# Loads of x that also wait for the first layer of six chunks earlier, in an attention pooling kernel

### What does this kernel compute?

```python
def _L0_rec_ref(queries, user_behaviors, masks, w1, b1, w2, b2, w3, b3):
    B, L, twoD = user_behaviors.shape            # 2048, 200, 128
    q = jnp.broadcast_to(queries[:, None, :], (B, L, twoD))
    feats = jnp.concatenate([q, user_behaviors, q - user_behaviors, q * user_behaviors], axis=-1)
    h = jax.nn.sigmoid(jnp.einsum('blf,fh->blh', feats, w1) + b1)    # 80 units
    h = jax.nn.sigmoid(jnp.einsum('blh,hk->blk', h, w2) + b2)        # 40 units
    scores = jnp.einsum('blk,ko->blo', h, w3) + b3
    valid = (masks != 0)[:, :, None]
    scores = jnp.where(valid, scores, NEG_LARGE)
    attn = jax.nn.softmax(scores, axis=1)
    return jnp.sum(attn * user_behaviors, axis=1)
```

### Which lines change?

The load of chunk i, for i from 6 on, also waits until TensorE has done both halves of the first layer of chunk i - 6. Number, size, order and buffers of the loads stay as they are. The mask pieces are issued by the same engine in the same order, so those behind the loads of chunks 8 and 12 come behind these waits too.

```diff
@@ -16,6 +16,7 @@
 CHUNKS = USERS // CHUNK
 BLOCK = 16
 XBUF = 32
+AHEAD = 6
 WBUF = 4
 WIDE = 3
 
@@ -214,6 +215,9 @@
             sp.dma_start(early_sb[:, :], early).then_inc(in_early, 16)
 
             def load_x(i):
+                if i >= AHEAD:
+
+                    sp.wait_ge(z1_mm, 2 * (i - AHEAD + 1))
                 if i >= XBUF:
 
                     sp.wait_ge(pooled, (i - XBUF + 1) * CHUNK)
```

### What did one profiled run look like?

The page is one execution under the profiler, slowest core; times in us unless marked ns, Lnnn a source line. Parts: engine busy times, 40 slices in busy tenths (PEclk is TensorE's granted clock), DMA queues, the critical chain, the costliest instruction groups (busy, mean ns, idle before and its releaser), DMA issues.

```text
span 189.0 us, 9380 instructions; the slowest of 8 cores (183.4 to 189.0 us)
## 1 busy us (share of the span) xinstructions
PE 160.7 (85%) x3880; PEld 118.7 (63%) x3880; DVE 118.6 (63%) x614; ACT 122.7 (65%) x344; POOL 98.9 (52%) x130
## 2 busy tenths in 40 slices
PE   0569869477498899999999999999999999999393
PEld 0447549356366767776797768867766777777121
DVE  4451065194240465598558855795588887979996
ACT  3048777184448777878787778777887788785000
POOL 1947646363436666676676666666666766100000
PEclk9999999999969999999999999999999999999855
DMA  5999999999998016664766476530000000000000
GB/s 131 252 300 314 320 312 327 321 325 317 306 334 293 15 32 195 178 202 123 228 180 190 118 219 185 165 117 3 5 3 3 3 5 5 3 3 3 2 29 2
DMA packets 10265, 28.69 MB, mean 152 GB/s; under 512 B 1264, under 2 KB 1392, under 8 KB 10224
## 3 DMA queue, kind: packets, MB, share of 16 engines
q1 hardware_dynamic: 10224, 28.10, 48.4%
HBM read 27.96 MB, written 0.13 MB: 149 GB/s over the span
## 4 chain that ended last, share of the span: by engine, by line
PE 65%; DVE 20%; issue 8%; DMA 3%; ACT 2%; SPq 0%; ACTq 0%; DVEq 0%
PE bank L408 29%; PE bank L426 20%; PE bank L459 9%; DVE xs L371 7%; PE bank L442 6%; DVE part L354 4%; DVE rest L356 3%; DMA xs<-in_xT 3%; DVE masked L346 2%; DVE part L359 2%; DVE parts L364 2%; ACT e L297 1%; ACT t L288 1%; DVE e_recip L352 1%; DVE bias L318 0%
## 5 line engine op out<-in xcount | busy, mean ns | idle before, releaser
L288 ACT ACTIVATE t<-bank,bias 128x200 f32<-128x200 f32 x256 | 88.9, 429 | 26.1 <-PE bank L408 16.6
L371 DVE SCALAR_TENSOR_TENSOR xs<-xs,bank 128x200 f32<-128x200 f32 x256 | 79.3, 359 | 34.8 <-PE bank L459 34.6
L408 PE MATMUL bank<-xs,wx 128*32 128x200 f32 (+1 forms) x1536 | 85.5, 343 | 11.1 <-DMA xs<-in_xT 6.8
L259 POOL TENSOR_TENSOR wx<-wx_raw,w_xbc 128x320 f32<-128x320 f32 x63 | 54.9, 872 | 59.2 <-PE bank L408 58.8
L408 PEld LDWEIGHTS bank<-xs,wx 128*32 128x32 f32 (+1 forms) x1536 | 52.4, 107 | 25.0 <-issue 15.0
L426 PE MATMUL bank<-t,w_all 128*9 128x200 f32 (+1 forms) x1024 | 60.9, 338 | 6.6 <-issue 6.6
L459 PE MATMUL bank<-parts,user_sel 128*32 128x200 bf16 x1024 | 51.7, 261 | 7.4 <-DVE xs L371 3.2
L249 POOL TENSOR_TENSOR wx_raw<-early_sb 128x320 f32<-128x320 f32 x63 | 46.4, 736 | 3.9 <-DMA early_sb<-in_early 3.9
L459 PEld LDWEIGHTS bank<-parts,user_sel 128*32 128x32 bf16 x1024 | 31.1, 98 | 24.7 <-issue 10.0
L426 PEld LDWEIGHTS bank<-t,w_all 128*9 128x9 f32 (+1 forms) x1024 | 32.9, 102 | 14.2 <-issue 8.2
L276 ACT ACTIVATE t<-bank 128x400 f32<-128x400 f32 x64 | 32.8, 512 | 11.3 <-PE bank L426 11.0
(11 more groups left out here) (25 smaller groups left out, 15.3 us busy)
## 6 DMA issues: line engine op xcount, KB each, us to landing
xs<-in_xT SPq DMA_DIRECT2D x64, 400.0 KB, 12.1
valid_i<-in_masks SPq DMA_DIRECT2D x2, 400.0 KB, 16.6
later_sb<-in_later SPq DMA_DIRECT2D x1, 316.5 KB, 6.6
valid_i<-in_masks SPq DMA_DIRECT2D x1, 300.0 KB, 10.8
early_sb<-in_early SPq DMA_DIRECT2D x1, 288.0 KB, 3.5
out<-pooled_sb SPq DMA_DIRECT2D x1, 120.0 KB, 2.4
out<-pooled_sb SPq DMA_DIRECT2D x1, 8.0 KB, 1.5
```

The lines of the kernel that those rows point to most:

```text
L259: nc.gpsimd.tensor_tensor(wx[:, i % WBUF, :, :], wx_raw[:, i % 2, :, :], w_xbc[:, :].rearrange("p (a h) -> p a h", a=1).broadcast_to([128, ...
L288: last = nc.scalar.activation(t1[:, i % 2, j, :], z1_ps[n][:, m * L:(m + 1) * L], ACT.Tanh, bias=bias1[:, j, i:i + 1], scale=0.5)
L371: nc.vector.scalar_tensor_tensor(x_of(u), x_of(u), 1.0, wide_ps[q % WIDE][:, m * L:(m + 1) * L], ALU.mult, ALU.mult, accum_out=pooled_sb[: ...
L408: last = nc.tensor.matmul(z1_ps[n][at:at + units, m * L:(m + 1) * L], wx[:, i % WBUF, j, h:h + units], x_of(i * CHUNK + j), start=True, st ...
```

### How long did it take before?

| | |
|---|---|
| time, median of 2 runs | 191.75 us (190.88 to 192.62) |
| profiled execution, its own time | 191.07 us |
| its span on the slowest core (core 5) | 189.0 us |
| spans of the 8 cores | 183.4 to 189.0 us |
| TensorE busy | 160.7 us, 85% of the span |
| ScalarE, VectorE, GpSimd busy | 65%, 63%, 52% |
| chain that ended last | TensorE 65%, VectorE 20%, issue 8%, DMA 3% |
| loads of x | 64 of 400.0 KB, 12.1 us from issue to landing (median) |

### What happened to the run time?

Change in run time: -5.0%.

| | before | after |
|---|---|---|
| time, median | 192.56 us (10 runs, 190.81 to 195.28) | 182.78 us (11 runs, 181.26 to 184.37) |
| ratio, 95% interval | | 0.9502 [0.9457, 0.9548] |
| spans of the 8 cores | 183.4 to 189.0 us | 177.2 to 180.7 us |
| loads of x, issue to landing (median) | 12.1 us | 3.9 us |
| share of issue in the chain that ended last | 8% | 4% |

A forecast was written before the change was run, and what follows sets the result against it. TensorE was taken as the limit from 62 to 170 us, late instructions as its wait from 30 to 60 us. Of 11.4 us (9.9 issue, 1.5 clock) three quarters, written 8.7, off 191.75 gave 183.0 us, range 180.0 to 188.0.

The forecast's parts named there:

- TensorE's "issue" idle: From 30 to 60 us, instructions arrive late behind the deep queue of loads: 9.9 us in pieces up to 2.6 us.
- TensorE is the limit behind 60 us: From 62 to 170 us TensorE is busy 9.5 to 10 us in each 10, so an earlier arrival reaches the end.
- x doesn't run out: Six loads ahead are about 11 us of early steps, while a 400 KB load takes 1.3 us at 320 GB/s.
- loading would last until about 150 us: Loads go on until about 150 us, at a DMA share that was harmless to TensorE at 70 to 120 us.
- The clock term: First and second layer just after a stall took 2.00 + 1.19 us against 1.01 + 0.68 usual: another 1.5 us.

### Why was the prediction right?

**The main cause.** The prediction read TensorE's "issue" idle as instructions that come late behind a deep queue of loads, and so it was: the change takes away TensorE's waits for its next block of instructions. Before, 32 loads of x were sent without a wait, the 16 DMA engines were 97 to 99% busy from 13 to 60 us, and in that stretch TensorE stopped after every block of about 124 matmuls (256 instructions with weight loads and waits), for up to 2.6 us on the slowest core, and went on 1.2 to 1.6 us after the packet with the next block had landed. With at most six loads ahead of the first layer the DMA engines are at 0.54 to 0.78 from 20 us on, and TensorE's issue idle, in the mean of the eight cores, falls from 9.4 to 2.2 us. The time fell by 9.8 us, from 192.56 to 182.78 us (ratio 0.9502 [0.9457, 0.9548]). Two reversals show the cause. With the wait kept for the early loads alone, the backlog formed at 70 to 100 us, the pieces came there (8.6 us on the slowest core between 60 and 110 us), and the time was that of before (193.4 us, ratio 0.9969). And 20 loads that nothing reads, put into the kernel before at 133 us with eight in flight, made four pieces of up to 2.6 us in a stretch that had none and cost 8.9 us (201.39 against 192.48 us).

**What bounds the kernel.** The prediction said that TensorE is the limit behind 60 us, so that what is won before reaches the end. It did. On the slowest cores of the profiled executions TensorE had done 1,088 of its 3,880 matmuls by 60 us after and 874 before. The 214 more are worth 9.2 us at the 23.3 matmuls a us at which the kernel before did its last 3,006 in 129.0 us; the kernel after did its last 2,792 at 23.1 a us, which takes about 1 us of that back, and the span fell by 8.3 us, from 189.0 to 180.7 us.

**x doesn't run out.** The prediction set 11 us of steps against 1.3 us for a load. A load landed 3.9 us after its issue in place of 12.1, and the profile after shows no wait for x behind the first load. The forecast that loading would last until about 150 us held too.

**The size of the sum.** The prediction took three quarters of 9.9 us of issue and 1.5 us of lowered clock as won; it wrote 8.7 us, but three quarters of 11.4 are 8.6. Of the 9.9 us of issue in the first 70 us, 1.9 us are left on the slowest core, so 8.0 us came back there, more than three quarters, and in the mean of the cores 7.2 of 9.4 us. The longest pieces that stayed, 1.7 and 1.9 us on two other cores, begin at 17 us, where the first loads and the masks still kept the DMA engines at 0.98 or more. With twelve loads ahead the backlog lasted longer, 5.8 us of issue stayed in the mean of the cores and the time was 188.3 us, so what is not won depends on how soon the backlog of the start is worked off. That 183.0 forecast and 182.8 measured lie so close is partly luck: the kernel before took 192.56 us in ten runs and not the 191.75 of the two that the forecast started from, and the time fell by 9.8 us and not 8.7.

**The clock term missed on the slowest core.** The prediction counted on 1.5 us (three quarters of them) from the granted clock, which had fallen behind a stall: 0.75 from 50.89 to 57.66 us, with a first layer at 2.00 us against 1.01 and a second layer at 1.19 us against 0.68. That usual second layer is this piece of the chain before:

```profile
16.00 0.68 PE bank L426 x16
```

That stretch is gone, but the slowest core after was granted 0.81 from 20 to 30 us, between the levels of 1.2 and 2.4 GHz (2.4 GHz is 1.00), and its layers took longer there:

```profile
20.77 1.23 PE bank L412 x24
22.00 0.82 PE bank L430 x16
```

TensorE had been busy for 3.2 us of the 5 us from 10 to 15 us and for 4.2 us from 15 to 20 us. That alone doesn't decide it: core 3, busy for 5.1 of the 7 us from 13 to 20 us against 6.2 on the slowest core, kept 1.00. Six of the eight cores had a clock of 1.00 from 20 to 33 us. So this term was not won on the core that sets the time.

**What stays open.** The trace shows when a block's packet moves, not when it was asked for. With the DMA engines full it began 4.7 us after the first instruction of the block before, without loads 1.2 us after it; it isn't shown whether these 3.5 us pass behind the packets of the loads at a DMA engine or further down in the memory. It isn't the whole backlog: a load of x took 16.3 us to land between 20 and 60 us before. The Trainium skill ("DMA: Bandwidth & Descriptors", section "Queues, rings and completion order") says that an engine goes round its queues, one packet at a time; by that a block would wait for a packet or so of the loads and not for the backlog, which agrees with the 3.5 us beside the 16.3. Nor is it settled how much the full engines count and how much the depth. The same 20 unread loads cost 8.9 us with eight in flight at a share of 0.95 to 1.00, while with two in flight at 0.7 two executions stood at 193.93 and 191.58 us beside 192.48. With three loads of x in flight, a share of 0.82 to 0.97 and 6.9 us of issue, the time was 189.8 us, beside 194.1 of the kernel before on that chip. A run at full share with one load in flight was not tried.

### What carries over to other kernels?

A row "issue" on the engine that sets the end isn't noise: count the instructions between two of its pieces. If the counts are equal, the DMA engines are full at that time, and each piece ends soon after a packet of the instruction queue, the engine waits for its own code. Loads that come long before they are needed aren't free then. Let them go a few chunks ahead of their consumer, so that the DMA engines keep some idle share; here six chunks ahead gave 182.8 us against 192.6 without a limit, and twelve gave 188.3 against 194.1 on another chip. And a backlog that is only put off comes back with its cost.

### What did the runs show of the hardware?

TensorE gets its code in blocks of 256 instructions (here about 124 matmuls with their weight loads), each in one packet of 16 KB. In none of these traces did the packet begin before TensorE had started the block before it; after a stall the new block began 1.2 to 1.6 us after the packet's end (53 blocks of the kernel before). With the DMA engines at 0.95 or more, TensorE lost up to 4.3 us at such a block (core 3 of the kernel in which the early loads alone wait); at a share of 0.54 to 0.78 mostly nothing, and about 1 us at times (0.97 us at 159 us with two unread loads in flight). A long stall can cost a second time: after some stalls of about 2.5 us the granted clock of the next block was 0.73 to 0.75, a mean of parts at 1.2 and at 2.4 GHz, and its 123 or 124 matmuls took 6.4 to 6.8 us in place of 4.7 to 4.9, as after the 2.46 us at 48.43 us before and the 2.58 us at 153.23 us with eight unread loads in flight. After the 2.62 us at 33.28 us before, the clock stayed at 1.00.
